# A graph network on one core: a gather ring of eight places, and the stores of gathered sums spread over the dense steps

### What does this kernel compute?

```python
def _egnn_conv(x, src, dst, edge_attr, W_msg, W_edge, W_root, b):
    msg = x[src] @ W_msg + edge_attr @ W_edge
    agg = jax.ops.segment_max(msg, dst, num_segments=x.shape[0])
    agg = jnp.where(jnp.isneginf(agg), 0.0, agg)
    return agg + x @ W_root + b

c1 = jax.nn.leaky_relu(_egnn_conv(X, src, dst, edge_attr, W1_msg, W1_edge, W1_root, b1))
c2 = jax.nn.leaky_relu(_egnn_conv(c1, src, dst, edge_attr, W2_msg, W2_edge, W2_root, b2))
out = _layernorm(x + c2, axis=-1)
```

### What was edited?

The ring XG gets 8 places in place of 6. The stores of the sums go from one a step in steps 57 to 105 to 49 in steps 56 to 97: the number stored by step i is the smallest whole number not under (i - 55) x 49 / 42, so most steps have one and every sixth has two.

```diff
-NXG, NSC, NHD, NSCAT = 6, 4, 3, 3
+NXG, NSC, NHD, NSCAT = 8, 4, 3, 3
...
+        def sums_by(i):
+
+            return min(G, max(0, -(-(i - NA) * G // (S2 - NA))))
+
...
                 if i + 2 < C:
                     load_dense(i + 2)
-                if 0 <= i - NA - 2 < G:
-                    store_agg(i - NA - 2)
+                for g in range(sums_by(i - 1), sums_by(i)):
+                    store_agg(g)
                 if 0 <= i - 3 < C:
                     store_dense(i - 3)
                 if 0 <= t < G:
```

### What did one profiled run look like?

The page is one execution under the profiler, slowest core; times in us unless marked ns, Lnnn a source line. Parts: engine busy times, 40 slices in busy tenths (PEclk is TensorE's granted clock), DMA queues, the critical chain, the costliest instruction groups (busy, mean ns, idle before and its releaser), DMA issues.

```text
span 1042.2 us, 22599 instructions
## 1 busy us (share of the span) xinstructions
PE 902.3 (87%) x5835; PEld 649.5 (62%) x5835; DVE 927.3 (89%) x3440; ACT 781.7 (75%) x2114; POOL 766.4 (74%) x793
## 2 busy tenths in 40 slices
PE   4799999999999999999899999999778887787850
PEld 2466666666666666666567667667567676676640
DVE  6899999999999999999899999999889998999970
ACT  3589999999999999998688888888645555555550
POOL 7777777777777777777777776777647777777775
PEclk9899999999999999999899999999989999999985
DMA  8578889989988988987577776776876667767720
GB/s 211 132 201 258 258 236 246 265 231 253 261 226 257 260 231 248 255 230 226 157 234 211 209 224 198 215 220 200 265 205 226 210 203 203 216 204 202 202 95 27
DMA packets 118256, 224.38 MB, mean 215 GB/s; under 512 B 25906, under 2 KB 46002, under 8 KB 118130
## 3 DMA queue, kind: packets, MB, share of 16 engines
q1 hardware_dynamic: 93042, 184.37, 59.5%
q0 software_dynamic: 25088, 38.59, 14.5%
HBM read 135.85 MB, written 87.00 MB: 214 GB/s over the span
## 4 chain that ended last, share of the span: by engine, by line
PE 40%; DVE 27%; issue 10%; DMA 9%; POOL 8%; ACT 4%; SPq 1%; DVEq 0%; ACTq 0%; POOLq 0%
PE p_c L524 8%; PE p_h L496 7%; DMA HD<-z_dst 5%; DVE ST L879 5%; DVE SC L927 4%; POOL YE L435 3%; DVE C L863 3%; POOL XG L435 3%; PE p_dst L579 3%; DVE Y L871 3%; PE p_msg L553 3%; DMA XA<-agg_src 3%; PE p_src L557 3%; PE p_x L504 3%; DVE MV L887 2%
## 5 line engine op out<-in xcount | busy, mean ns | idle before, releaser
L715 ACT ACTIVATE YN<-Y,NM,RS 128x96 f32<-128x96 f32 x686 | 265.5, 460 | 14.0 <-DVE NM L896 14.0
L435 POOL DMA_INDIRECT XG<-table,aggi x196 | 191.8, 979 | 79.1 <-issue 55.7
L475 POOL DMA_INDIRECT out_rows<-YE,outi x196 | 197.3, 1006 | 67.1 <-issue 57.6
L435 POOL DMA_INDIRECT XG<-in_xrows,srci x196 | 187.7, 958 | 60.1 <-issue 59.4
L435 POOL DMA_INDIRECT YE<-in_xrows,dsti x196 | 187.9, 959 | 59.7 <-issue 58.5
L496 PE MATMUL p_h<-XT,wr 128*96 128x512 f32 x306 | 158.4, 599 | 0.8 <-issue 0.8
L879 DVE BATCH_NORM_STATS2 ST<-Y 128x6 f32<-128x96 f32 x784 | 145.3, 247 | 13.6
L524 PEld LDWEIGHTS p_c<-wr,H 128*128 128x128 f32 x880 | 112.3, 194 | 60.3 <-DVE C L863 34.3
L524 PE MATMUL p_c<-wr,H 128*128 128x96 f32 x880 | 120.5, 281 | 16.2 <-DVE C L863 16.2
L927 DVE TENSOR_TENSOR_SCAN SC<-RUN,SC,p_msg 96x512 f32<-96x512 f32 x96 | 121.6, 1267 | 0.5 <-PE p_msg L594 0.5
L762 ACT ACTIVATE HDR<-HD 96x512 f32<-96x512 f32 x49 | 30.8, 629 | 99.9 <-DMA HD<-z_dst 99.9
(11 more groups left out here) (145 smaller groups left out, 2128.3 us busy)
## 6 DMA issues: line engine op xcount, KB each, us to landing
XT<-in_xcols SPq DMA_DIRECT2D x98, 384.0 KB
out_rows<-YN SPq DMA_DIRECT2D x98, 384.0 KB
RUN<-same_run SPq DMA_DIRECT2D x98, 192.0 KB, 4.6
SB<-in_src_flat SPq DMA_DIRECT2D x49, 256.0 KB
root_src<-RT SPq DMA_DIRECT2D x49, 192.0 KB
table<-ROW SPq DMA_DIRECT2D x49, 192.0 KB
z_dst<-HD SPq DMA_DIRECT2D x49, 192.0 KB
agg_src<-XG SPq DMA_DIRECT2D x49, 192.0 KB, 4.0
```

Source lines behind the costliest of these rows:

```text
L435: pool.indirect_dma_start(out=to, out_offset=None, in_=rows, in_offset=bass.IndirectOffsetOnAxis(ap=idx, axis=0))\
L475: pool.indirect_dma_start(out=out, out_offset=bass.IndirectOffsetOnAxis(ap=outi[:, t:t + 1], axis=0), in_=YE[:, t, :], in_offset=None).the ...
L715: last = act.activation(YN[:, c % NYN, r, :], Y[:, c % NY, r, :], ACT.Identity, bias=NM[:, c % NLN, r:r + 1], scale=RS[:, c % NLN, r:r + 1])
```

### How fast was the old version?

| | |
|---|---|
| time, median of 3 runs | 1044.31 us (1042.74 to 1047.2) |
| profiled execution: its own time, its span | 1043.93 us, 1042.2 us |
| busy: PE, DVE, ACT, POOL | 87%, 89%, 75%, 74% of the span |
| POOL gathers of sums, L435 | 196, busy 191.8 us, mean 979 ns |
| POOL scatters, L475 | 196, busy 197.3 us, mean 1006 ns |
| POOL, gathers of sums waiting for a store to agg_src | 21.3 us in 20 waits, longest 4.5 us |
| POOL, scatters waiting for normalised rows | 9.2 us in 6 waits, longest 4.3 us |
| ACT waiting for the load HD<-z_dst | 99.9 us in 45 waits |
| stores to agg_src, first and last issued | 519.9 us, 795.2 us |

### What happened to the run time?

New time over old: 1.0064, so slower.

| | before | after |
|---|---|---|
| time, median of 11 runs each | 1045.48 us (1042.17 to 1047.3) | 1051.89 us (1048.14 to 1053.92) |
| ratio of the times, 95% interval | | 1.0064 [1.0049, 1.0079] |
| profiled execution: its own time, its span | 1043.93, 1042.2 us | 1052.23, 1050.4 us |
| gathers of sums waiting for a store | 21.3 us | none listed |
| scatters waiting for normalised rows | 9.2 us in 6 waits | 34.9 us in 4 waits |

TensorE's granted clock does not account for it: executions at the same mean granted clock of 0.967 took 1048.14 to 1052.72 us after the change and, timed beside the experiments, 1042.3 to 1044.62 us before.

The account below looks back on a forecast made before the run. It took GpSimd, issuing indirect transfers from start to end, to bound the kernel; 1044.3 us plus a 7 us slip of the first load of sums, less 2 us given back, made 1049 us, range 1041 to 1055.

Parts of the forecast that it names:

- the main term: At the start of the second edge pass, the first load of sums slips 6 to 8 us; 7 us entered the sum.
- forecast slip of 7 us: First load of sums at step 95 goes out 6 to 8 us later; PE and the first three scattered groups slip too.
- the same sum: Whole kernel: 1044.3 us, plus 7 us slip, less 2 us given back, makes 1049 us.
- GpSimd's earlier end of gathering buys nothing: Gathering ends near 747 us, some 20 us earlier, without gain alone: the first scatter waited for normalised rows until 773.21 us.
- The opening claim: GpSimd bounds the kernel, issuing indirect transfers one after another from start to end.
- the first load of sums slips behind the store of group 46: Sync queue, step 95: it must first store up to group 46, landing about 740 to 742 us; slip 6 to 8 us.
- The pace: Gathers of sums on GpSimd: (267.9 - 21.3) / 195 = 1.265 us each, 5.06 us a group.
- the loss is one wait: Only step 95's late first load costs time: 6 to 8 us, for which PE waits and three scattered groups slip.
- The 2 us given back for steps 98 to 105: Steps 98 to 105 carry no stores and no gathers beside them; 2 us comes off the time.
- The way to the other side: Transition steps, about 8 us each, are limited by late stores and gathers; third group ready 5 us sooner, time 1039 us.

### Why was the prediction right?

The main cause of the outcome is a wait in the sync engine's in-order queue: stores pulled ahead of the landing of their gathers hold back the dense loads and the first load of sums, the second edge pass starts 10.55 us later, and the scatters, which run back to back on GpSimd from the third group on, end 8.3 us later in the profiled execution. The kernel took 1.0064 of the time of before. With the ring of 8, the stores one a step as before, and nothing added but one such wait ahead of the first load of sums, it took 1.0054; with the same spreading three steps later, so that the gathers have landed, 0.9987, which cannot be told from no change.

The forecast was 1049 us, with a chance of 0.45 for slower by over 0.5% and 0.42 for within 0.5%; the measured median is 1051.89 us, 0.64% slower (interval 0.49 to 0.79%). The direction and the mechanism came out as forecast, the main term too small. With the 10.55 us by which the first sums came late in place of the forecast slip of 7 us, the same sum gives 1044.3 + 10.55 - 2 = 1053 us. Point by point:

- That GpSimd's earlier end of gathering buys nothing was right. The last gather started at 750.16 instead of 767.93 us, and the first scatter then waited 33.38 us for rows. With the ring of 8 alone the kernel took 1043.72 us, 0.999 of before. The opening claim, that GpSimd bounds the kernel from start to end, therefore does not hold in the dense stage: there, from 500 to 740 us, PE was busy 224.67 of 240 us before the change, and gathers that ended 16.6 us earlier moved nothing. It holds for the scatters from the third group on.
- That the first load of sums slips behind the store of group 46 was right, and mis-sized: 6 to 8 us were forecast, 11.9 us came (734.21 to 746.08 us). Most of the excess lies in the start of that group's last gather, put at 736.6 us and measured at 740.17 us; it then took 5.00 us to land, inside the 3 to 5.5 us allowed. Another 0.9 us is what the forecast left out, the issuing of two stores between the landing and the load (745.17 to 746.08 us). The pace had been worked out as 1.265 us a gather, by taking the whole 21.3 us of waits off the span. But each of those 20 waits holds the 0.30 us that also stands between two gathers that wait for nothing. With 15.3 us taken off instead, the pace is 1.295 us; the gathers of after ran at (750.16 - 499.87) / 195 = 1.284 us.
- That the loss is one wait was incomplete. The step that failed is to look only at step 95. A gather group costs 4 x 1.284 = 5.14 us, and 7 of them in 6 steps make 6.0 us a step, against 5.6 us that a dense step took before. A pair of stores first took 4.71 us to go out at 581.26 us, and from 620.91 us on the dense loads went out 5.97 us apart on average, to the last at 740.22 us, against 5.63 us before: the queue was paced by the gathers. PE waited 6.0 us in all for dense chunks, and 6.5 of the 10.55 us were lost before the first load of sums was wanted. The two parts do not add up to more than the landing of the gathers dictates: in the run with only the one wait added, PE's dense steps were on time, the gathers landed at 745.30 us, the wait for the sums was 9.90 us, and the time was about the same, 1050.17 us.
- The 2 us given back for steps 98 to 105, which no longer carry stores and gathers, were near in size: from the first transposes of sums to the third scatter it took 46.3 us instead of 47.5 us, and from there to the last scatter 1.1 us less. That the missing stores are the reason is not shown: with the ring of 8 alone, which keeps them in these steps, the first stretch took 45.7 us. The way to the other side, a third group ready 5 us sooner through shorter transition steps, did not come about: its first scatter started 9.4 us later, and the stretch before it was shorter by only 1.2 us.

The Trainium skill, in the section "Anatomy of one DMA — SWDGE (gpsimd) path" of "DMA: Bandwidth & Descriptors", says that DMA engines do not wait on semaphores and that any such wait is made on the issuing sequencer before dispatch; the section is on transfers that GpSimd issues, the statement on DMA engines in general. The trace agrees, here for the sync engine: the 95.4 us are listed as waits of the sync queue itself, and the loads behind the stores show their issue late.

### What carries over to other kernels?

Before a transfer is moved forward in an in-order queue, compare the time at which its data land with the time at which the queue would reach it, step by step: a transfer that is early by its step number is late for all that stands behind it. A producer that needs 6.0 us for what is asked of it in a 5.6 us step turns the queue into its own clock. Issuing the stores three steps later, at the same rate, took the loss away (1044.31 against 1044.62 us of the kernel before); earliness that no consumer needs is worth less than slack. And before time is freed on an engine, look at what its next work waits for: here all of it became idle time ahead of the first scatter.

### What did the runs show that was not expected?

A wait's total by releaser holds the ordinary issue gap as well: over 20 waits the 0.30 us made up 6 of the 21.3 us, and a pace worked out from the total was 2.3% too fast (1.265 against 1.295 us; the gathers after the change ran at 1.284 us). And the load of gathered sums, 192 KB, let PE begin from 3.5 us (745.71 to 749.16 us, with one wait added) to 7.6 us (738.31 to 745.91 us, with the stores last in each step) after its issue in these runs. In the slowest case a dense chunk of 384 KB had been issued 0.94 us ahead of it; but before the change one had been issued 1.33 us ahead, and PE began after 5.0 us, so the chunk alone is not shown to be the reason.
